# All nine stacking transfers of an image issued by GpSimd, in a grouped convolution on eight cores

## The chip, the cores and the metric

One Trainium2 chip, all 8 of its cores. Each core works on 16 of the 128 images, and no core talks to another. The metric is device microseconds of the slowest core. The kernel before takes 242.04 us, the median of 3 runs (241.37 to 242.62).

## What is computed

A pre-activation convolution layer with a residual: x has the shape (128, 128, 48, 48) in float32. Each image is group-normalised (32 groups of 4 channels, no affine part); its 128 channels are then five sets with a depthwise convolution of their own: 32 centre channels with 3x3 taps and four sets of 24 with five taps in a line (horizontal, vertical, two diagonals). Small matrices mix the results, and x is added.

```
yc  = dwconv(xc, cen_tensor)                     # 32 channels, 3x3
yh, yv, yd1, yd2 = dwconv of 24 channels each, five taps on a line
out_cen  = cen2cen yc + par2cen (yh + yv) + dia2cen (yd1 + yd2)
out_dirs = [cen2dir yc + dir2dir t for t in (yh, yv, yd1, yd2)]
return x + concat([out_cen] + out_dirs)          # of gn(x)
```

## The kernel before, in words

**Tiles.** An image is 128 partitions (channels) of 2304 pixels. It is cut into five chunks, four of ten rows (480 pixels) and one of eight (384): 80 chunks in all, numbered t = 5 m + c for image m. The convolution runs on TensorE. Normalised values are split into two float16 parts, high and low, which lie in `split` (L125), rows padded to a pitch of 50. For the matmul each channel needs four neighbouring partitions that hold high, high and low part (three copies, the fourth slot is empty) and each tile of 32 channels lies in a block of its own along the free dimension: this is `stacked` (L126), three buffers. DMAs from SBUF to SBUF bring `split` into that order (`stack_copy`, L255): three copies (0 and 1 are the high part, 2 the low part), each in three pieces (`PARTS`, L67): piece 0 reads 64 partitions (some 300 KB), pieces 1 and 2 read 32 each (some 150 KB). So an image has nine stacking transfers, 1.8 MB.

**Order of a chunk.** For chunk t TensorE does 36 convolution matmuls (`conv`, L699; nine taps for four tiles), which write `y_ps`, and three chunks later 12 mixing matmuls (`mix`, L724), which write `out_ps`. ScalarE makes the high part of y (`y_hi`, L438), VectorE the low part (`y_lo`, L596) and adds the residual into `images` (`add_residual`, L602). Each engine has its program written out chunk by chunk; semaphores join them. The convolution of the first chunk of an image waits for the whole stack of that image (`wait_stacked`, L222); within a convolution nothing is waited for.

**Work ahead.** While TensorE is at chunk t, ScalarE normalises chunk t + 11 (`NORM_AHEAD`, L80; listed one by one for the first chunks in L79): a float32 copy (`xn_piece`, L420) and the high part (L426). GpSimd subtracts the two for the low part (`low_part`, L361, L371). VectorE takes the statistics of chunk t + 18 (L508), and a short chain of small steps over VectorE, TensorE and ScalarE gives scale and bias of an image. `split` has NR = 2 buffers: before ScalarE writes image m it waits until image m - 2 is stacked (`place_free`, L410).

**Queues.** SP (SyncE) issues, in the order written at L302 to L338: the first loads, the stacking of images 0 and 1, and then for each step t first piece 0 of the three copies of image m, when t is one step after that image's last chunk was normalised; then a store of half an image five steps behind (L284); then a load of half an image 22 chunks ahead (L276). Halves are 30 rows (720 KB) and 18 rows (432 KB). Before a piece SP waits for the image's high part (`hi_made`, L261) or low part (L220), before a store for the additions (`added`, L285). GpSimd issues pieces 1 and 2 of the three copies, six transfers in a row, after the low part of the image's last chunk (`stack_rest`, L383, called at L402 and L406). SP's transfers run on the hardware queue q1, GpSimd's on the software queue q0; code of the engines comes over queues named instruction.

```
for t in range(T + STORE_LAG):                              # SP, L321
    for m in range(2, B):
        if t == normalised_step(m) + 1:
            for copy in range(COPIES):
                stack_copy(sp, m, copy, 0, stack_loaded[m % ER])
    ...store(m, h) when t == NCH * m + HALVES[h][1] + STORE_LAG
    ...load(m, h) when t == max(0, NCH * m - LOAD_AHEAD) + 2 * h
for t in range(3 * NCH, T):                                 # GpSimd, L403
    low_part(t)
    if t % NCH == NCH - 1:
        stack_rest(t // NCH)
```

Of the kernel before, what the change touches and what calls it, by code (L numbers as in the profile page):

```python
# [47 lines left out]
NCH = len(ROWS)  # L48
# [16 lines left out]
COPIES = 3  # L65
SLOTS = 4
PARTS = [(8, 24), (0, 8), (24, 32)]  # L67

XN = 3
XR = 8  # L70
NR, ER = 2, 3
YR, OR = 4, 3
YS = 6
Y_SCALE = 16.0
# [32 lines left out]
def build(nc, x_in, tables_in, out):  # L107
    B = x_in.shape[0]
# [5 lines left out]
    with ctx:  # L114
# [6 lines left out]
        def sem(name):  # L121
            return ctx.enter_context(nc.semaphore(name))
# [63 lines left out]
        first_lo_made = sem("first_lo_made")  # L186
        stack_loaded = [sem(f"stack_loaded{s}") for s in range(ER)]
        first_stacked = [[sem(f"first_stacked{m}_{h}") for h in range(2)] for m in range(2)]
        rest_loaded = [sem(f"rest_loaded{s}") for s in range(ER)]
        y_made = sem("y_made")  # L190
        y_hi_made = sem("y_hi_made")
        y_lo_made = sem("y_lo_made")
# [1 line left out]
        added = sem("added")  # L194
# [16 lines left out]
        def wait(eng, s, count):  # L211
            if count > 0:
                eng.wait_ge(s, count)
# [8 lines left out]
        def wait_stacked(eng, m):  # L222

            if m < 2:
                for h in range(2):
                    eng.wait_ge(first_stacked[m][h], 16 * COPIES)
            else:
                n = m // ER + (1 if m % ER == 2 else 0)
                eng.wait_ge(stack_loaded[m % ER], 16 * COPIES * n)
                eng.wait_ge(rest_loaded[m % ER], 16 * 2 * COPIES * n)  # L230

        def normalised(t):

# [10 lines left out]
        def normalised_step(m):  # L244

            return min(t for t in range(-1, T) if normalised(t + 1) >= NCH * (m + 1))
# [23 lines left out]
        @block.sync  # L270
        def _(sp):
            def half(ap, h):
                first, last = HALVES[h]
                return ap[:, ROW0[first] * HW:(ROW0[last] + ROWS[last]) * HW]

            def load(m, h):  # L276
                if m == XR - 1:
                    wait_low(sp, NCH - 1)
                    sp.wait_ge(first_lo_made, len(VECTOR_LOW))

                wait(sp, stored[m % XR][h], 16 * (m // XR))
                sp.dma_start(half(images[:, m % XR, :], h), half(x_d[m, :, :], h)).then_inc(loaded[m % XR][h], 16)

            def store(m, h):  # L284
                sp.wait_ge(added, NCH * m + HALVES[h][1] + 1)  # L285
                sp.dma_start(half(out_d[m, :, :], h), half(images[:, m % XR, :], h)).then_inc(stored[m % XR][h], 16)

            def stack_first(m, copy, h):

                first, last = HALVES[h]  # L290
                sp.wait_ge(stack_zeroed[m], ZEROED[m])
                if copy < 2:
                    sp.wait_ge(hi_made, NCH * m + last + 1)
                else:
                    for c in range(first, last + 1):
                        wait_low(sp, NCH * m + c)
                a, b = span(first, last)
                b = min(b, SPAN)
                sp.dma_start(stacked[copy:P - SLOTS + copy + 1:SLOTS, m, :, BASE + a:BASE + b],
                             split[:, m, copy // 2, a:b]).then_inc(first_stacked[m][h], 16)  # L300

            for k, (first, last) in enumerate(PIECES):  # L302
                a, b = ROW0[first] * HW, (ROW0[last] + ROWS[last]) * HW
                sp.dma_start(images[:, 0, a:b], x_d[0, :, a:b]).then_inc(first_loaded[k], 16)  # L304
            sp.dma_start(tables[:, :], tables_in).then_inc(tables_loaded, 16)
            for m in (1, 2):
                for h in range(2):
                    load(m, h)
            load(3, 0)
            for copy in range(COPIES):  # L310
                stack_first(0, copy, 0)
            for copy in range(2):
                stack_first(0, copy, 1)
            load(3, 1)
            stack_first(0, 2, 1)
            for h in range(2):
                load(4, h)
            for h in range(2):
                for copy in range(COPIES):
                    stack_first(1, copy, h)  # L320
            for t in range(T + STORE_LAG):  # L321
                for m in range(2, B):
                    if t == normalised_step(m) + 1:
                        for copy in range(COPIES):
                            stack_copy(sp, m, copy, 0, stack_loaded[m % ER])
                for m in range(B - 1):
                    for h in range(2):
                        if t == NCH * m + HALVES[h][1] + STORE_LAG:
                            store(m, h)
                for m in range(LOADED, B):  # L330
                    for h in range(2):
                        if t == max(0, NCH * m - LOAD_AHEAD) + 2 * h:
                            load(m, h)

            for c in range(NCH):
                sp.wait_ge(added, NCH * (B - 1) + c + 1)
                sp.dma_start(pixels(out_d[B - 1, :, :], c),
                             pixels(images[:, (B - 1) % XR, :], c)).then_inc(stored[(B - 1) % XR][0], 16)  # L338

            for s in range(XR):  # L340
                for h in range(2):
                    own = [m for m in range(s, B, XR) if m < B - 1]
                    sp.wait_ge(stored[s][h], 16 * (len(own) + (NCH if s == (B - 1) % XR and h == 0 else 0)))

        @block.gpsimd
        def _(pool):

            for e in (0, 2):
                blocks = slice(VECTOR_ZEROS if e == ER - 1 else 0, TILES)
                nc.gpsimd.memset(stacked[:, e, blocks, :].bitcast(U32), 0).then_inc(stack_zeroed[e], 1)  # L350

            def first_normalise(t):
                m, c = divmod(t, NCH)
                pool.wait_ge(norm_ready, m + 1)
                if t - XN >= NCH:
                    wait_low(pool, t - XN)
                nc.gpsimd.tensor_scalar(xn(t), pixels(images[:, m, :], c),
                                        norm_scale[:, m:m + 1], norm_bias[:, m:m + 1],
                                        ALU.mult, ALU.add).then_inc(first_xn_made, 1)

            def low_part(t):  # L361
                m, c = divmod(t, NCH)


                pool.wait_ge(hi_made, t + 1)
                if t in POOL_XN:
                    pool.wait_ge(first_xn_made, POOL_XN.index(t) + 1)
                elif t in SCALAR_XN:
                    pool.wait_ge(second_xn_made, SCALAR_XN.index(t) + 1)
                at = ROW0[c] * PITCH  # L370
                nc.gpsimd.tensor_tensor(  # L371
                    rows(split[:, m % NR, 1, :], at, ROWS[c]),
                    xn(t).rearrange("p (r w) -> p r w", w=HW),
                    rows(split[:, m % NR, 0, :], at, ROWS[c]), ALU.subtract).then_inc(lo_made, 1)

            def weight_table(j):

                diag = tables[:, T_DIAG:T_DIAG + WIDE]
                diag = bass.AP(tensor=diag.tensor, offset=diag.offset, ap=[diag.ap[0], [0, PASSES], diag.ap[1]])
                nc.gpsimd.tensor_tensor(conv_w16[:, j, :, :], diag, across(tap_part[:, j, :], WIDE),  # L380
                                        ALU.mult).then_inc(weights_made, 1)

            def stack_rest(m):  # L383
                for copy in range(COPIES):
                    for part in (1, 2):
                        stack_copy(pool, m, copy, part, rest_loaded[m % ER])

            for e in range(ER):
                pool.wait_ge(stack_zeroed[e], ZEROED[e])
            for t in (2, 3):  # L390
                first_normalise(t)
            for t in (2, 4):
                low_part(t)
            pool.wait_ge(taps_made, 1)
            for j in range(TILES):
                weight_table(j)
            for m in (1, 2):
                for t in range(NCH * m, NCH * m + 2):
                    first_normalise(t)
                for t in range(NCH * m, NCH * (m + 1)):  # L400
                    low_part(t)
            stack_rest(2)  # L402
            for t in range(3 * NCH, T):  # L403
                low_part(t)
                if t % NCH == NCH - 1:
                    stack_rest(t // NCH)  # L406

        @block.scalar
        def _(act):
# [441 lines left out]
```

## Time and profile before

| | before |
|---|---|
| median of 3 runs | 242.04 us |
| the profiled execution | 241.9 us |
| its span, slowest core (core 5) | 240.0 us |
| spans of the 8 cores | 232.5 to 240.0 us |
| busy: PE, DVE, ACT, POOL | 206.3, 175.8, 160.6, 140.1 us |
| granted TensorE clock, mean of core 5 | 0.998 |
| bytes moved by DMA, core 5 | 68.03 MB, 283 GB/s |

The span runs from the first to the last instruction of the slowest core; the time of the execution has 1.9 us around it. PE is TensorE, PEld its weight loads, DVE is VectorE, ACT ScalarE, POOL GpSimd, SP SyncE (a q behind a name is the engine's sequencer, which issues DMAs). In a timeline each row is a start, a length, an engine, a line, an operation, output <- inputs, shapes, a count, and in brackets the idle time of the engine before it with what ended it; "issue" means that the profile shows nothing that was waited for.

### The profile page before, as it was taken

How to read it: one execution, taken by the hardware profiler on the slowest of the kernel's cores; microseconds unless marked ns; L12 is line 12 of the kernel's file. 1: busy time of each engine (PE TensorE's matmuls, PEld its weight loads, DVE VectorE, ACT ScalarE, POOL GpSimd, SP SyncE). 2: the span in 40 equal slices, each digit the busy share in tenths (PEclk: the TensorE clock that was granted, in tenths of full speed). 3: DMA queues.
4: the chain of work that ended last, by engine and by line, in shares of the span. 5: the costliest groups of instructions: out<-in, count | busy, mean ns of one | idle time of the engine just before them, and what ended most of it. 6: DMA issues, size and time to landing. Idle time of an engine off the chain costs nothing.

```text
span 240.0 us, 9683 instructions; the slowest of 8 cores (232.5 to 240.0 us)
## 1 busy us (share of the span) xinstructions
PE 206.3 (86%) x4130; PEld 164.3 (68%) x4130; DVE 175.8 (73%) x407; ACT 160.6 (67%) x253; POOL 140.1 (58%) x177
## 2 busy tenths in 40 slices
PE   0198869859895999999799897969799999999993
PEld 0055556438593797778668594957669899978991
DVE  4589998874974888978859595876859794545454
ACT  8171977969484887878768685866958888832320
POOL 9465797787633667576655838375573949460000
PEclk9999999999999999999999999999999999999999
DMA  7998994999799599999998998989796857687135
GB/s 150 291 329 274 337 323 155 310 331 342 263 285 350 223 333 357 333 360 322 341 326 295 341 306 318 299 305 329 264 302 236 288 221 275 238 294 286 59 146 197
DMA packets 21930, 68.03 MB, mean 283 GB/s; under 512 B 6016, under 2 KB 7936, under 8 KB 21888
## 3 DMA queue, kind: packets, MB, share of 16 engines
q1 hardware_dynamic: 15168, 54.50, 66.7%
q0 software_dynamic: 6720, 12.91, 16.3%
q8 instruction: 33, 0.54, 0.9%
q14 instruction: 9, 0.07, 0.1%
HBM read 19.05 MB, written 18.87 MB: 158 GB/s over the span
## 4 chain that ended last, share of the span: by engine, by line
PE 74%; DVE 12%; issue 7%; DMA 3%; ACT 2%; SPq 1%; DVEq 0%; ACTq 0%
PE y_ps L718 55%; PE out_ps L731 18%; DVE piece_stats L508 4%; DMA images<-x 3%; DVE y_sb L599 1%; DVE split L591 1%; DVE images L606 1%; ACT split L426 1%; PE stat_ps L742 1%; DVE chan_stats L512 1%; ACT xn_piece L420 1%; SPq L304 1%; ACT y_sb L442 0%; DVE mix_w L643 0%; PE stat_ps L750 0%
## 5 line engine op out<-in xcount | busy, mean ns | idle before, releaser
L718 PE MATMUL y_ps<-stacked,conv_w 128*32 128x480 f16 (+1 forms) x2880 | 175.9, 361 | 11.0 <-issue 10.9
L718 PEld LDWEIGHTS y_ps<-stacked,conv_w 128*32 128x32 f16 x2880 | 122.3, 96 | 35.9 <-issue 15.0
L371 POOL TENSOR_TENSOR split<-xn_piece,split 128x480 f16<-128x480 f32 (+1 forms) x75 | 77.1, 1034 | 62.9 <-ACT split L426 60.9
L442 ACT ACTIVATE y_sb<-y_ps,y_scale 128x480 f16<-128x480 f32 (+1 forms) x80 | 51.5, 643 | 55.3 <-PE y_ps L718 55.3
L599 DVE SCALAR_TENSOR_TENSOR y_sb<-y_ps,y_scale,y_sb 128x480 f16<-128x480 f32 (+1 forms) x80 | 55.4, 692 | 41.7 <-ACT y_sb L442 40.9
L731 PE MATMUL out_ps<-y_sb,mix_w 128*32 128x480 f16 (+1 forms) x960 | 77.4, 358 | 3.4 <-issue 3.2
L426 ACT ACTIVATE split<-images,norm_bias,norm_scale 128x480 f16<-128x480 f32 (+1 forms) x80 | 60.1, 761 | 2.5 <-DVE norm_bias L550 2.5
L420 ACT ACTIVATE xn_piece<-images,norm_bias,norm_scale 128x480 f32<-128x480 f32 (+1 forms) x71 | 53.9, 760 | 2.2 <-DMA stacked<-split 2.2
L508 DVE BATCH_NORM_STATS2 piece_stats<-images 128x6 f32<-128x480 f32 (+1 forms) x80 | 49.3, 630 | 8.0 <-DMA images<-x 8.0
L731 PEld LDWEIGHTS out_ps<-y_sb,mix_w 128*32 128x32 f16 x960 | 46.7, 96 | 11.9 <-issue 4.1
L606 DVE SCALAR_TENSOR_TENSOR images<-out_ps,images 128x480 f32<-128x480 f32 (+1 forms) x80 | 49.9, 627 | 2.2 <-PE out_ps L731 2.2
L265 POOL DMA_DIRECT2D stacked<-split x84 | 45.7, 546 | 2.5 <-issue 0.4
L742 PE MATMUL stat_ps<-chan_stats,tables 128*32 128x1 f32 x128 | 5.6, 173 | 14.5 <-DVE chan_stats L512 14.5
L742 PEld LDWEIGHTS stat_ps<-chan_stats,tables 128*32 128x32 f32 x128 | 5.8, 111 | 16.9 <-issue 10.7
L447 ACT ACTIVATE std<-stat_ps,eps 128x1 f32<-128x1 f32 x16 | 4.0, 250 | 8.8 <-PE stat_ps L750 8.8
L758 PE MATMUL out_ps<-stacked 128*96 128x480 f16 x34 | 9.6, 455 | 0.0
L522 DVE SCALAR_TENSOR_TENSOR spread<-mean_gap,chan_stats 128x1 f32<-128x1 f32 x16 | 9.1, 566 | 0.1
L350 POOL MEMSET stacked<- 128x5212 uint32 (+1 forms) x2 | 7.7, 3898 | 0.3 <-POOLq L841 0.3
L758 PEld LDWEIGHTS out_ps<-stacked 128*96 128x96 f16 x34 | 5.1, 154 | 4.0 <-issue 2.4
L750 PEld LDWEIGHTS stat_ps<-spread,tables 128*32 128x32 f32 x128 | 5.5, 111 | 2.9 <-DVE spread L522 2.4
L750 PE MATMUL stat_ps<-spread,tables 128*32 128x1 f32 x128 | 5.8, 173 | 1.3 <-DVE spread L522 1.3
L528 DVE RECIPROCAL newton<-std 128x1 f32<-128x1 f32 x16 | 2.6, 163 | 5.2 <-ACT std L447 5.1
(40 smaller groups left out, 47.8 us busy)
## 6 DMA issues: line engine op xcount, KB each, us to landing
stacked<-split SPq DMA_DIRECT2D x42, 299.8 KB, 4.0
stacked<-split POOLq DMA_DIRECT2D x84, 149.9 KB, 4.8
images<-x SPq DMA_DIRECT2D x15, 720.0 KB, 9.5
out<-images SPq DMA_DIRECT2D x15, 720.0 KB, 7.6
images<-x SPq DMA_DIRECT2D x16, 432.0 KB, 8.4
out<-images SPq DMA_DIRECT2D x15, 432.0 KB, 7.2
stacked<-split SPq DMA_DIRECT2D x6, 375.0 KB, 4.7
stacked<-split SPq DMA_DIRECT2D x6, 224.5 KB, 3.9
```

Of the source, the lines that this page charges most:

```text
L265: eng.dma_start(stacked[SLOTS * a + copy:SLOTS * (b - 1) + copy + 1:SLOTS, e, :, BASE:BASE + SPAN], split[SLOTS * a:SLOTS * b, n, copy // ...
L371: nc.gpsimd.tensor_tensor(rows(split[:, m % NR, 1, :], at, ROWS[c]), xn(t).rearrange("p (r w) -> p r w", w=HW), rows(split[:, m % NR, 0, : ...
L420: return nc.scalar.activation(xn(t), pixels(images[:, m % XR, :], c), ACT.Identity, bias=norm_bias[:, m % 4:m % 4 + 1], scale=norm_scale[: ...
L426: nc.scalar.activation(rows(split[:, m % NR, 0, :], ROW0[c] * PITCH, ROWS[c]), px.rearrange("p (r w) -> p r w", w=HW), ACT.Identity, bias= ...
L442: nc.scalar.activation(y_sb[:, t % YS, 0, 0:n], y_ps[:, t % YR, 0:n], ACT.Identity, scale=y_scale[:, 0:1]).then_inc(y_hi_made, 1)
L508: nc.vector.bn_stats(piece_stats[:, m % 2, c, :], pixels(images[:, s, :], c)).then_inc(stats_made, 1)
L599: nc.vector.scalar_tensor_tensor(y_sb[:, t % YS, 1, 0:n], y_ps[:, t % YR, 0:n], y_scale[:, 0:1], y_sb[:, t % YS, 0, 0:n], ALU.mult, ALU.su ...
L606: nc.vector.scalar_tensor_tensor(px, out_ps[:, t % OR, 0:ROWS[c] * HW], 1.0 / Y_SCALE, px, ALU.mult, ALU.add).then_inc(added, 1)
L718: mm = nc.tensor.matmul(y_ps[WIDE * j:WIDE * (j + 1), t % YR, 0:ROWS[c] * HW], conv_w16[:, j, k, :], rows(stacked[:, m % ER, j, :], BASE + ...
L731: mm = nc.tensor.matmul(out_ps[own, t % OR, 0:n], mix_w16[:, w, own], y_sb[:, t % YS, y, 0:n], start=(k == 0), stop=(k == 2))
L742: mm = nc.tensor.matmul(stat_ps[own, 2 * (m % 2):2 * (m % 2) + 1], group_mean[:, own], chan_stats[:, m % 2, 0:1], start=True, stop=True)
L758: nc.tensor.matmul(out_ps[0:96, 0, 0:TILES * 120], stacked[:, ER - 1, 0, 0:96], stacked[:, ER - 1, :, 0:120], start=True, stop=True)
```

## The change

From image 2 on all nine stacking transfers of an image are issued by GpSimd, on one semaphore per buffer. They are no longer issued in one burst: the three pieces of copy 0 go out before the low part of the next image's first chunk, those of copy 1 before its second chunk's, those of copy 2 before its third chunk's; for the last image all nine go out at the end. SP issues only loads and stores (and the stacking of images 0 and 1); a load gets a wait for `added` at t - 5 - h. `split` has three buffers instead of two, so ScalarE waits for image m - 3 to be stacked, and VectorE clears the gaps of one more buffer at the start.

```
-NR, ER = 2, 3
+NR, ER = 3, 3
...
-        rest_loaded = [sem(f"rest_loaded{s}") for s in range(ER)]
...
                 n = m // ER + (1 if m % ER == 2 else 0)
-                eng.wait_ge(stack_loaded[m % ER], 16 * COPIES * n)
-                eng.wait_ge(rest_loaded[m % ER], 16 * 2 * COPIES * n)
+                eng.wait_ge(stack_loaded[m % ER], 16 * len(PARTS) * COPIES * n)
...
             for t in range(T + STORE_LAG):
-                for m in range(2, B):
-                    if t == normalised_step(m) + 1:
-                        for copy in range(COPIES):
-                            stack_copy(sp, m, copy, 0, stack_loaded[m % ER])
...
                         if t == max(0, NCH * m - LOAD_AHEAD) + 2 * h:
+                            wait(sp, added, t - 5 - h)
                             load(m, h)
...
-            def stack_rest(m):
-                for copy in range(COPIES):
-                    for part in (1, 2):
-                        stack_copy(pool, m, copy, part, rest_loaded[m % ER])
+            def stack(m, copy):
+                for part in range(len(PARTS)):
+                    stack_copy(pool, m, copy, part, stack_loaded[m % ER])
...
-            stack_rest(2)
             for t in range(3 * NCH, T):
+                if t % NCH < COPIES:
+                    stack(t // NCH - 1, t % NCH)
                 low_part(t)
-                if t % NCH == NCH - 1:
-                    stack_rest(t // NCH)
+            for copy in range(COPIES):
+                stack(B - 1, copy)
```

## Rows read from the trace of the kernel before

**Rows 1.** The page, parts 1, 3 and 6: busy time, two queues, one kind of transfer.
```profile
PE 206.3 (86%) x4130; PEld 164.3 (68%) x4130; DVE 175.8 (73%) x407; ACT 160.6 (67%) x253; POOL 140.1 (58%) x177
...
q1 hardware_dynamic: 15168, 54.50, 66.7%
...
q8 instruction: 33, 0.54, 0.9%
...
stacked<-split SPq DMA_DIRECT2D x42, 299.8 KB, 4.0
```

**Rows 2.** The table of waits: who for whom, us in total, times, longest.
```profile
PE y_ps L718 <- issue: 10.9, 7, 2.6
...
PE out_ps L731 <- issue: 3.2, 2, 1.9
...
ACT xn_piece L420 <- DMA stacked<-split: 2.2, 1, 2.2
```

**Rows 3.** Timeline of PE, the first chunk of image 8.
```profile
131.17 0.64 PE L718 MATMUL y_ps<-stacked,conv_w 128*32 128x480 f16 x6
132.88 0.80 PE L718 MATMUL y_ps<-stacked,conv_w 128*32 128x480 f16 x12 [1.07 <-issue]
```

**Rows 4.** Stretches: two waits' ends; image 13, unbroken. Columns: us, PE, PEld, DVE, ACT, POOL, clock, DMA, GB/s.
```profile
119.89:132.88 12.99, 11.92 (x250) 9.56 (x251) 9.87 (x24) 9.96 (x16) 7.46 (x10) 1.00 0.95 316
...
198.34:210.10 11.76, 11.76 (x247) 11.46 (x241) 6.21 (x10) 9.68 (x16) 8.18 (x12) 1.00 0.72 261
```

**Rows 5.** DMA queues from 117.2 to 118.6: packets, MB, share.
```profile
q1 hardware_dynamic: 107, 0.53, 97.4%
q8 instruction: 1, 0.02, 4.8%
```

**Rows 6.** Timeline of PE, where the two longest waits end.
```profile
52.42 0.81 PE L718 MATMUL y_ps<-stacked,conv_w 128*32 128x480 f16 x12 [2.56 <-issue]
...
76.08 0.80 PE L718 MATMUL y_ps<-stacked,conv_w 128*32 128x480 f16 x10 [2.56 <-issue]
```

**Rows 7.** Timeline of VectorE, 66 to 82 us.
```profile
75.66 0.66 DVE L508 BATCH_NORM_STATS2 piece_stats<-images 128x6 f32<-128x480 f32 x1 [3.36 <-DMA images<-x]
```

**Rows 8.** Waits of the SP queue: us in total, times, longest.
```profile
SPq L261 <- ACT split L426: 86.1, 14, 8.9
```

**Rows 9.** Timeline of the SP queue, 60 to 65 us.
```profile
60.41 1.83 SPq L265 DMA_DIRECT2D stacked<-split  x3
...
63.67 0.91 SPq L282 DMA_DIRECT2D images<-x  x1
```

**Rows 10.** Timelines around image 6: ScalarE, GpSimd, then PE's first matmul of it.
```profile
91.26 0.69 ACT L426 ACTIVATE split<-images,norm_bias,norm_scale 128x384 f16<-128x384 f32 x1
...
96.27 0.78 ACT L426 ACTIVATE split<-images,norm_bias,norm_scale 128x480 f16<-128x480 f32 x1
...
92.03 0.89 POOL L371 TENSOR_TENSOR split<-xn_piece,split 128x384 f16<-128x384 f32 x1 [1.18 <-ACT split L426]
92.86 0.57 POOL L265 DMA_DIRECT2D stacked<-split  x1
...
104.60 0.43 PE L718 MATMUL y_ps<-stacked,conv_w 128*32 128x480 f16 x3
```

**Rows 11.** GpSimd's pieces: all 84, then the bursts at 92 to 96 and 61 to 65.
```profile
L265 POOL DMA_DIRECT2D stacked<-split x84: 537/537/745, 39.9 to 213.6; - x84
...
DMA to landing us min/median/max: 3.0/4.8/9.7
...
DMA to landing us min/median/max: 3.9/4.8/6.5
...
DMA to landing us min/median/max: 3.8/5.6/9.7
```

**Rows 12.** The low parts on GpSimd: ns min/median/max, first and last start, forms.
```profile
L371 POOL TENSOR_TENSOR split<-xn_piece,split x75: 885/1067/1086, 25.5 to 209.9; 128x480 f16<-128x480 f32 x60, 128x384 f16<-128x384 f32 x15
```

**Rows 13.** Timeline of VectorE, the first 10 us.
```profile
0.91 0.31 DVE L648 MEMSET split<- 128x96 uint32 x2 [0.91 <-PEq L841]
...
3.60 1.28 DVE L508 BATCH_NORM_STATS2 piece_stats<-images 128x6 f32<-128x480 f32 x2 [1.03 <-DMA images<-x]
```

## The prediction

> **What bounds the kernel now.** I read the page first: TensorE (PE) is busy 206.3 of 240.0 us [rows 1], so the end is set by its start, its own work and its waits. An image that runs without a wait takes 11.76 us [rows 4]; what can be gained is what PE waits for. The table of waits gives most of them no cause: 10.9 us before convolution matmuls and 3.2 us before mixing ones, nine waits, 14.1 us [rows 2]. They are not one thing. **(1)** The wait of 2.56 us that ends at 52.42 [rows 6] is for image 2's stack: ScalarE waits 2.2 us for a stacking transfer that the table names [rows 2], and the ends coincide. **(2)** The wait of 2.56 us that ends at 76.08 [rows 6] stands beside VectorE's wait for a load, 3.36 us up to 75.66 [rows 7]: the statistics of that piece come before the spread that PE needs half a microsecond later. **(3)** The other seven, 9.0 us together, mostly come in the middle of a convolution, after 6 of its 36 matmuls [rows 3], where the program has no wait at all. Between two of them PE issues 250 matmuls and 251 weight loads [rows 4]. The instruction queue moves 33 packets, 0.54 MB [rows 1], so some 16 KB each, for 8,260 matmuls and weight loads: one packet holds about 250 instructions, and an image is two packets. One such packet runs between 117.2 and 118.6, shortly before PE goes on at 119.89 [rows 4], while the SP queue fills 97.4% of the DMA time [rows 5]. So these are waits for code that arrives late behind bulk transfers; the stretch around it has a DMA share of 0.95, the image without a wait 0.72 [rows 4].
>
> The SP queue carries 54.50 MB [rows 1], of which the 42 large stacking pieces are 42 x 299.8 KB = 12.6 MB. SP waits 86.1 us in 14 times for ScalarE's last high part ahead of them [rows 8], and loads and stores stand behind that wait: load 7 goes out at 63.67, after pieces issued at 60.41 [rows 9].
>
> **The change, part by part.** The sum is made against the profiled execution, 241.9 us (span 240.0 and 1.9 around it), 0.1 below the median shown, 242.04.
>
> *Loads and stores leave earlier.* SP no longer waits for ScalarE; it waits for the additions, as each store did. The new wait before a load asks for a count that the store ahead of it has already waited for, so nothing new is queued behind it. A load moves forward by up to the 8.9 us of the longest wait removed [rows 8]. Load 7 is the one that VectorE wants 3.36 us earlier [rows 7], so wait (2) loses its reason; code may still be late there. Bounds 0 and -2.56; I take -2.0, as the shift is larger than the delay.
>
> *Image 2's stack.* Today GpSimd issues six pieces at once; now the low copy goes out after two chunks of image 3, some 5 us later, but with no 0.9 MB ahead on SP's queue and only its own 0.6 MB. The six pieces of a burst land 3.8 to 9.7 us after issue [rows 11]. With the slowest figure kept, 5 us later is +5; with the fastest, wait (1) goes: -2.56. I take -0.5, since halving the bytes in the burst should bring the landing near the low end.
>
> *Code waits (3), 9.0 us.* The bytes per image don't change, so these need not go. But today 0.9 MB of pieces, then 0.86 MB, then 1.44 MB stand in one line on SP's queue; afterwards the pieces stand in another, in three portions. Bounds: all go, -9.0, or three more images get one of the mean 1.3, +3.9. I take -3.5, nearer the middle, because the image without a wait shows what a lighter queue does, yet the share stays near 0.95 while loads last. The Trainium skill (Runtime: NRT & Kernel Launch, Instruction fetch mechanics) says that instructions are refilled in 16 KiB blocks and that crossing a block is mostly hidden; the size agrees with the 33 packets, the hiding does not agree with rows 3 and 5. By the page this term would be 0 and the sum 242.1.
>
> *Stacks arrive later in every image.* This is the price. For image 6 [rows 10]: the last high part ends at 91.95 and its low part at 92.92. Three issues at 0.57: 94.6. Low part, 1.07 [rows 12]: 95.7. Three issues: 97.4 (ScalarE has the next high part at 97.05). Low part: 98.5. The last three issues start at 98.5, 99.1 and 99.6. PE starts image 6 at 104.60, so the last piece has 5.0 us to land. Landing takes 3.0 to 9.7 with a median of 4.8 over 84 pieces, 3.9/4.8/6.5 in this image's burst [rows 11]. The last portion is 0.6 MB, what four of the six old pieces carried, so just above that median: I take 5.5, 0.5 late. Seven chunks lie between the high part and the start that needs it, with another image start among them, so two images share a delay: 0.25 us x 11 images (5 to 15) = +2.75. Bounds: 0 at 3.9; at 9.7 it is 4.7 late, 2.35 x 11 = +26.
>
> *GpSimd.* 42 more issues: 24 us more busy time. Per image 4 x 1.07 + 0.89 + 9 x 0.57 = 10.3 us of 11.76 [rows 4, 10, 12]: it still fits, and the low parts wait for ScalarE as before. Without that cover the added 1.7 us per image would show. The issue of a 64-row piece by GpSimd is in no row; 537 to 745 ns for every piece of 32 rows [rows 11] is nearest; twice that is the upper bound (a rival below).
>
> *Third split buffer.* ScalarE no longer waits for the stack of two images back: its one wait, 2.2 us [rows 2], goes, hidden behind PE's wait (1). One more clearing by VectorE, 0.16 us [rows 13], lies before its wait of 1.03 us for the first load; without that cover it would cost 0.16.
>
> **Sum:** -2.0 - 0.5 - 3.5 + 2.75 = -3.25: 241.9 - 3.3 = **238.6 us**.
>
> **Rivals.** *A, slower: the low copy lands late in every image.* Loads and stores of 1.44 MB now start just when the last portion is issued, and the two queues share the same engines. For it: the burst beside the large transfers of 61 to 65 us landed up to 9.7 us after issue [rows 11]. Against it: that was the sixth piece of a burst, the new one is the third. At 8.1 us, half-way between the slowest pieces of the two bursts, it is 3.1 late: 1.55 x 11 = +17; PE standing at the image's start gives the code time to arrive, -9.0, and the loads still gain 2.5: 247.4 us. It decides once the last piece needs more than 6.1 us: 1.1 late, 0.55 per image, 6.0 in all, what the other terms give. *B, no change: the code waits stay.* Bytes and engines are the same, so 9.0 us remain, and loads (-2.5) and late stacks (+2.75) cancel: 242.2 us. For it: the DMA share of 0.95 [rows 4]. Against it: SP's wait of 86.1 us [rows 8] is real and does delay a load that PE feels [rows 6, 7]. The Trainium skill (DMA: Bandwidth & Descriptors, Rules for kernel authors) says that spreading transfers over issuers gives no bandwidth, since all run on the same 16 engines; the share of the two queues in these rows does not contradict it. *C, slower: GpSimd becomes the bound.* If a 64-row piece takes twice 0.57, an image needs 12.0 us there, over the 11.76 of PE, and the low copy is 1.7 later still, 2.2 in all: 1.1 x 11 + 0.24 x 11 - 9.0 - 2.5 = +3.2: 245.1 us. Against it: all issues take the same 537 ns, whatever stands before them.
>
> **How the numbers follow.** The forecast has 0.52, A 0.23, B 0.20, C 0.05. What this kernel's measurement can tell from no change is about 0.5%, 1.2 us. Faster: 0.52 and 0.04 of B, 0.56. Same: 0.14 of B. Slower: A, C and 0.02 of B, 0.30. The forecast's own range is 234 (code waits gone but for 1.1 us) to 240.8. The range adds B and A up to its price: 234 to 248. Left out are the rest of A and a gain of all waits at once.
>
> **What would show it.** Right: VectorE's wait for a load near 75 is gone and SP has no wait for ScalarE; the waits of PE without a cause sum to some 6 us less, those for stacks to 2 or 3 us more; GpSimd's busy time is near 164 us. A shows as waits of PE at each image's start that name a stacking transfer, with landing times over 6 us for the third piece. B shows as the same nine waits two code packets apart. C shows as GpSimd idle time near zero while loads last, and issues over 1 us. The forecast is wrong if waits for stacks exceed 6 us in all, or if the code waits keep their 9 us.

## The result and the profile after

The changed kernel takes 261.97 us, the median of 4 runs (257.95 to 263.56); beside it the kernel before takes 242.33 us (4 runs, 241.37 to 243.02). The ratio is 1.0721, 95% interval 1.0579 to 1.0863: **slower by 7.2%**, where 238.6 was forecast and the range ended at 248. Two of the four runs (263.56 and 262.41) were in a slower state of the chip; the ratio, like those below, leaves such runs out. The profiled execution takes 261.52 us, its slowest core (core 4) a span of 259.6, against 240.0 before.

The page, parts 1 to 4 and 6: busy time; PE's busy share and its granted clock, in tenths, in 40 slices; queues (packets, MB, share); the chain that ended last; DMA issues with the median us to landing.

```profile
PE 212.4 (82%) x4130; PEld 163.0 (63%) x4130; DVE 178.1 (69%) x408; ACT 160.5 (62%) x253; POOL 161.2 (62%) x219
...
PE   0098878809999299699959699798969999999994
...
PEclk9999999977999989799999999799999999999999
...
q1 hardware_dynamic: 11808, 41.61, 48.8%
q0 software_dynamic: 10080, 25.80, 27.2%
...
PE 43%; DMA 22%; DVE 11%; issue 9%; POOL 8%; ACT 5%; SPq 0%; DVEq 0%; POOLq 0%; ACTq 0%
...
stacked<-split POOLq DMA_DIRECT2D x42, 299.8 KB, 2.9
stacked<-split POOLq DMA_DIRECT2D x84, 149.9 KB, 4.0
```

The pieces have left SP's queue [rows 1], and their median landing is no worse than before (2.9 and 4.0 us against 4.0 and 4.8): a median over all pieces hides what decides. PE is busy 6.1 us longer than in [rows 1] with the same 4130 matmuls, and idle 13.5 us longer (47.2 against 33.7).

The table of waits (us in total, times, longest):

```profile
PE y_ps L713 <- DMA stacked<-split: 24.1, 9, 7.9
...
DVE piece_stats L503 <- DMA images<-x: 5.8, 4, 2.2
...
PE out_ps L726 <- issue: 2.1, 1, 2.1
```

What answers to [rows 2] has changed places: the waits without a cause fell from 14.1 us in nine to 2.1 in one, and nine waits for a stacking transfer, 24.1 us, came instead, all at the first chunk of an image. 7.9 of them are image 2's, 16.2 those of images 4 to 11. The other cores show the same: their waits for stacks come to 17.5 to 25.6 us.

Around image 8, the timelines of the SP queue, of GpSimd and of PE:

```profile
139.22 0.34 SPq L284 DMA_DIRECT2D out<-images  x1
139.67 0.37 SPq L280 DMA_DIRECT2D images<-x  x1
```

```profile
135.24 1.62 POOL L263 DMA_DIRECT2D stacked<-split  x3
139.32 1.06 POOL L366 TENSOR_TENSOR split<-xn_piece,split 128x480 f16<-128x480 f32 x1 [2.46 <-ACT split L421]
140.33 1.62 POOL L263 DMA_DIRECT2D stacked<-split  x3
```

```profile
135.07 2.06 PE L713 MATMUL y_ps<-stacked,conv_w 128*32 128x480 f16 x36 [2.62 <-DMA stacked<-split]
...
149.50 2.06 PE L713 MATMUL y_ps<-stacked,conv_w 128*32 128x480 f16 x36 [2.22 <-DMA stacked<-split]
```

A store and a load, 720 KB each, go out on SP's queue at 139.22 and 139.67; the low copy's three pieces (the third *portion*, as the three pieces of one copy are called from here on) follow on GpSimd's queue from 140.33. What the queues then move, first from 141 to 144, then from 144.5 to 147 (packets, MB, share of the 16 engines):

```profile
q1 hardware_dynamic: 147, 0.75, 100.6%
q0 software_dynamic: 4, 0.01, 1.2%
```

```profile
q0 software_dynamic: 227, 0.58, 58.3%
q1 hardware_dynamic: 97, 0.37, 37.1%
```

For 3 us the pieces get 4 packets of 151; then their 0.58 MB run. The landing of these three (min/median/max), and of the three of image 13, when no load is left:

```profile
DMA to landing us min/median/max: 6.2/6.2/8.0
```

```profile
DMA to landing us min/median/max: 3.7/4.0/4.9
```

The last one, issued at 141.41, lands at 149.46, and PE starts image 8 at 149.50. Its two fellows have landed by 147.1; its own last packets then stand behind the smaller store and load, issued at 144.19 and 144.63, for from 147 to 148.5 the queues move

```profile
q1 hardware_dynamic: 181, 0.57, 94.0%
q0 software_dynamic: 10, 0.02, 6.2%
```

There is also a loop. Between the second and third portion GpSimd does the low part of the next image's second chunk, and that waited 2.46 us for ScalarE, whose pace hangs on PE; PE had just started image 7 late by 2.62 us. So a late image delays the third portion of the next: its last issue comes 9.7 us after the last high part here and 13.5 for image 5 (84.09 to 97.6), where I had worked out 7.6.

### The profile page after: what moved, and what is told of

It is laid out like the page before. It is cut to its first block, busy times and chain, and to the rows that moved or that the text cites. A ratio compares the mean times of both kernels' runs of the same rounds, so it can differ in the third digit from the quotient of the medians.

```text
span 259.6 us, 9688 instructions; the slowest of 8 cores (251.1 to 259.6 us)
## 1 busy us (share of the span) xinstructions
PE 212.4 (82%) x4130; PEld 163.0 (63%) x4130; DVE 178.1 (69%) x408; ACT 160.5 (62%) x253; POOL 161.2 (62%) x219
## 4 chain that ended last, share of the span: by engine, by line
PE 43%; DMA 22%; DVE 11%; issue 9%; POOL 8%; ACT 5%; SPq 0%; DVEq 0%; POOLq 0%; ACTq 0%
PE y_ps L713 33%; DMA stacked<-split 19%; PE out_ps L726 9%; POOL stacked L263 6%; DVE piece_stats L503 4%; DMA images<-x 3%; POOL split L366 2%; ACT split L421 2%; ACT xn_piece L415 1%; ACT y_sb L437 1%; DVE y_sb L594 1%; DVE split L586 1%; DVE images L601 1%; SPq L302 0%; DVE chan_stats L507 0%
## 5 line engine op out<-in xcount | busy, mean ns | idle before, releaser
L713 PE MATMUL y_ps<-stacked,conv_w 128*32 128x480 f16 (+1 forms) x2880 | 173.0, 370 | 24.1 <-DMA stacked<-split 24.1
L713 PEld LDWEIGHTS y_ps<-stacked,conv_w 128*32 128x32 f16 x2880 | 115.8, 98 | 54.5 <-DMA stacked<-split 28.3
L726 PE MATMUL out_ps<-y_sb,mix_w 128*32 128x480 f16 (+1 forms) x960 | 71.1, 363 | 2.2 <-issue 2.1
L263 POOL DMA_DIRECT2D stacked<-split x126 | 68.1, 544 | 0.4
L726 PEld LDWEIGHTS out_ps<-y_sb,mix_w 128*32 128x32 f16 x960 | 43.1, 98 | 11.8 <-issue 4.7
L737 PE MATMUL stat_ps<-chan_stats,tables 128*32 128x1 f32 x128 | 4.6, 173 | 16.0 <-DVE chan_stats L507 15.9
L517 DVE SCALAR_TENSOR_TENSOR spread<-mean_gap,chan_stats 128x1 f32<-128x1 f32 x16 | 10.8, 672 | 0.1
L745 PEld LDWEIGHTS stat_ps<-spread,tables 128*32 128x32 f32 x128 | 4.2, 110 | 4.3 <-DVE spread L517 3.7
L352 POOL TENSOR_SCALAR images<-images,norm_scale,norm_bias 128x480 f32<-128x480 f32 x2 | 2.3, 1176 | 6.8 <-DVE norm_bias L545 6.8
```

The costliest lines, as they stand in the source:

```text
L263: eng.dma_start(stacked[SLOTS * a + copy:SLOTS * (b - 1) + copy + 1:SLOTS, e, :, BASE:BASE + SPAN], split[SLOTS * a:SLOTS * b, n, copy // ...
L517: nc.vector.scalar_tensor_tensor(spread[:, :], mean_gap[:, :], mean_gap[:, :], chan_stats[:, m % 2, 1:2], ALU.mult, ALU.add).then_inc(spre ...
L713: mm = nc.tensor.matmul(y_ps[WIDE * j:WIDE * (j + 1), t % YR, 0:ROWS[c] * HW], conv_w16[:, j, k, :], rows(stacked[:, m % ER, j, :], BASE + ...
L726: mm = nc.tensor.matmul(out_ps[own, t % OR, 0:n], mix_w16[:, w, own], y_sb[:, t % YS, y, 0:n], start=(k == 0), stop=(k == 2))
```

## Experiments

The "before" of each comparison ran on the same chip as its kernel.

**1. One burst.** The nine pieces of an image go out together after its last low part:

```
             for t in range(3 * NCH, T):
-                if t % NCH < COPIES:
-                    stack(t // NCH - 1, t % NCH)
                 low_part(t)
+                if t % NCH == NCH - 1:
+                    for copy in range(COPIES):
+                        stack(t // NCH, copy)
```

(image 2's burst goes ahead of the loop, and the nine at the end go.)

> The changed kernel with one thing undone: GpSimd issues all nine pieces of an image in a row, right after the low part of its last chunk, and not three per chunk. Theory S (the spreading is the cost: the third portion goes out only after the low parts of two chunks of the next image, which follow TensorE): the last piece goes out 6 us after the last high part instead of 7 to 10, lands 6 to 7 us later, and the time is back at 240 to 247 us. Theory Q (the software queue is the cost: nine pieces on it land late whenever they are issued): the waits of TensorE for stacks stay over 15 us and the time stays over 254 us.

Measured: 247.28 us (246.19 to 248.92), ratio 1.0216 (1.0139 to 1.0294). The waits of its slowest core, core 1:

```profile
PE y_ps L714 <- DMA stacked<-split: 9.3, 4, 6.5
...
PE y_ps L714 <- issue: 4.9, 3, 1.9
```

So over two thirds of the loss came with the spreading; the rest did not. Image 2 still waits 6.48 us, though its nine pieces are issued from 39.6 to 44.4, and 4.9 us without a cause are back.

**2. Piece 0 back on SP, the six others spread two per chunk.**

```
+                for m in range(2, B):
+                    if t == normalised_step(m) + 1:
+                        for copy in range(COPIES):
+                            stack_copy(sp, m, copy, 0, stack_loaded[m % ER])
...
-                for part in range(len(PARTS)):
-                    stack_copy(pool, m, copy, part, stack_loaded[m % ER])
+                for part in (1, 2):
+                    stack_copy(pool, m, copy, part, rest_loaded[m % ER])
```

> The changed kernel with the other thing undone: piece 0 of each copy is on SyncE's queue as before the change, and GpSimd still spreads its other six pieces, two per chunk. Theory S: the last piece goes out about 6.5 us after the last high part or later and TensorE still waits for stacks at most image starts: 248 to 260 us. Theory Q: with the software queue relieved of half its bytes the waits go, 240 to 246 us.

Measured: 254.62 us (250.95 to 255.55), ratio 1.0514 (1.0423 to 1.0604). The waits of its slowest core, core 2:

```profile
PE y_ps L719 <- issue: 15.0, 7, 3.9
```

Two semaphores are waited for here, as in the kernel before, and the profile names no cause; but 14.4 of the 15.0 us stand at the first chunk of images 2, 4, 5, 6, 8 and 9, where PE goes on 0.1 us after the image's last piece has landed. So GpSimd's share of the work is not the price: with its old 140 us busy and six pieces the spread portions still land too late, from image 4 to 11 with a store issued 1.7 us and a load 1.0 to 1.3 us ahead of the last piece.

**3. Stores, and the loads behind them, two chunks later.**

```
-                sp.wait_ge(added, NCH * m + HALVES[h][1] + 1)
+                sp.wait_ge(added, NCH * m + HALVES[h][1] + 3)
```

> The changed kernel, but SyncE lets each store, and the load behind it, wait for two more chunks to be added, so that the large store and load no longer go out together with the third portion of pieces. If the long landing of that portion (8 us) is a meeting with those 1.44 MB: it lands within 6 us, the waits for stacks fall by half and the time falls to 250 to 256 us. If it is the software queue's own pace, or the lateness of the issue alone: 259 to 265 us, landing unchanged.

Measured: 241.74 us (240.84 to 243.91, 10 runs), ratio 1.0008 (0.9965 to 1.0051). The same portions at the same places, and the whole loss is gone. The waits of core 5, and its queues from 48 to 52:

```profile
PE y_ps L713 <- DMA stacked<-split: 9.2, 4, 6.8
```

```profile
q1 hardware_dynamic: 146, 0.75, 90.0%
...
q0 software_dynamic: 11, 0.01, 0.9%
```

6.80 of the 9.2 us are image 2's. There the third portion (47.33 to 48.4) still stands behind a store and a load (46.78 and 47.18): again 11 packets against 146. From image 6 on no image waits: their last pieces land 3.0 to 5.6 us after issue, against 6.9 to 10.5 for images 4 to 11 of the changed kernel.

**4. Light stores.** The changed kernel stores only 16 of the 128 channels of images 0 to 14, so that the output of 112 channels is left out; the loads stay.

```
-                sp.dma_start(half(out_d[m, :, :], h), half(images[:, m % XR, :], h))
+                sp.dma_start(half(out_d[m, :, :], h)[0:16, :], half(images[0:16, m % XR, :], h))
```

> The changed kernel with its stores cut to 16 of the 128 channels (images 0 to 14; that part of the output is left out), so that 0.09 MB and not 0.72 MB go out ahead of the large load that stands before the third portion. Theory O (a portion issued behind a large store and load waits until these have moved, whichever queue it is on): the last piece lands about 2 us earlier, 5 to 6.5 us after its issue instead of 8, waits for stacks fall to a third of their 24 us, 235 to 246 us. Rival (the software queue has its own slow pace, whatever stands on the other): landing stays near 8 us and the time over 256 us.

Measured: 246.82 us (2 runs), beside 241.73 for the kernel before. The waits for stacks fall to 12.9 us in seven (core 2), the landing of the last pieces of images 4 to 11 to 5.6 to 7.8 us. The time lies just above theory O's range, and the waits fell to half, not to a third. Without seven eighths of the stores' bytes about half of these waits and a quarter of the loss remain; the load ahead of the portion is still there.

**5. Statistics, normalisation and loads two chunks further ahead.**

```
-NORM_AHEAD = 11
+NORM_AHEAD = 13
...
-STATS_AHEAD = 18
+STATS_AHEAD = 20
...
-LOAD_AHEAD = 22
+LOAD_AHEAD = 24
```

> The changed kernel with normalising, statistics and loads two chunks further ahead of the convolution (13, 20 and 24 instead of 11, 18 and 22): all nine pieces go out 4.9 us earlier against the convolution that needs them, still behind the same transfers. If the loss is only that the last piece lands 1 to 3 us after its image could start: the waits from image 5 on go, the wait of image 2 (7.9 us) stays, 240 to 248 us. If the lateness grows by itself (a wait of TensorE delays the high parts that the third portion stands behind): the same, as the loop has slack then. If the DMA total is what binds: over 254 us.

Measured: 240.45 us (239.29 to 241.95, 10 runs), ratio 0.9961 (0.9925 to 0.9997). The last pieces still take long (image 8: issued at 122.5, landed at 131.7), but PE comes for them at 134.78. One wait for a stack is left that matters, image 2's 3.70 us. The loss needs both the late landing and the short lead, though this run also moves the loads against the pieces (here a store stands 4.9 and a load 2.5 us ahead of the last piece, in the changed kernel 2.2 and 1.7).

**6. The third split buffer alone**, on the kernel before.

```
-NR, ER = 2, 3
+NR, ER = 3, 3
```

> The kernel before the change with a third split buffer alone. Theory S and theory Q: nothing that TensorE waits for depends on it, 240 to 244 us. The rival that the third buffer itself costs (ScalarE runs ahead, other addresses in SBUF): over 246 us.

Measured: 241.74 us (238.87 to 243.86, 10 runs), ratio 1.0054 (0.9959 to 1.0149): no difference that these runs tell from none.

**7. Later stores and image 2's pieces in one burst**; experiment 3 and this:

```
+            for copy in range(COPIES):
+                stack(2, copy)
             for t in range(3 * NCH, T):
-                if t % NCH < COPIES:
+                if t % NCH < COPIES and t >= 4 * NCH:
```

> The changed kernel with stores and loads two chunks later, and image 2 alone stacked in one burst. Without the burst image 2 waited 6.8 us and the granted clock stood at half for 6.8 us after it, as its third portion went out just behind the first large store and load. Theory O: the burst is out before these, the wait of image 2 falls to 0 to 2 us and the clock stays at 1.0: 232 to 237 us, faster than both kernels. Rival (image 2 waits because its pieces share the engines with the loads of images 5 and 6 in any order): the wait stays over 5 us, 240 to 243 us.

Measured: 236.50 us (235.21 to 239.55, 6 runs), ratio 0.9772 (0.9717 to 0.9827): **faster than both kernels**. The waits of its slowest core, core 2:

```profile
PE y_ps L715 <- DMA stacked<-split: 2.1, 2, 1.1
...
PE y_ps L715 <- issue: 0.6, 1, 0.6
```

**8. Later stores and a burst for every image**; experiments 1 and 3 together, with both diffs.

> All nine pieces of every image in one burst on GpSimd's queue, and stores and loads two chunks later. Theory O: nothing large stands before the burst, stacks land within 7 us of the last issue, no waits for stacks: 232 to 238 us. Theory S as it was put first (the spreading costs, not what stands before the pieces): no better than the burst alone, 246 to 249 us.

Measured: 241.86 us (12 runs), ratio 1.0026 (0.9975 to 1.0077): **a miss**, as what experiments 1 and 3 had gained did not add up. On core 5 there are four waits for stacks, 4.1 us, and the landing over all pieces (min/median/max) is

```profile
DMA to landing us min/median/max: 2.4/6.2/11.9
```

where experiment 7 has a median of 4.5. Image 8's nine pieces go out from 117.0 to 121.9, after a large store and load at 113.7 and 114.2, and the last lands at 130.2. In experiment 7 that pair is issued at 113.4 and 113.8, the three portions follow from 116.4 to 122.8, and the last piece lands at 127.9. In both, the smaller store and load go out in the midst of the nine (118.25 and 119.09 here, 117.63 and 118.47 there). The large pair already lands later here, 5.8 and 8.2 us after issue against 4.3 and 7.1, so at least part of the delay is there before the burst begins; where it starts, these runs do not show. The burst helps where nothing large is issued near it, as for image 2 in experiment 7.

**9. Image 2's burst alone**, without the later stores.

```
+            for copy in range(COPIES):
+                stack(2, copy)
             for t in range(3 * NCH, T):
-                if t % NCH < COPIES:
+                if t % NCH < COPIES and t >= 4 * NCH:
```

> The changed kernel with one part undone: image 2's nine pieces go out in one burst again, all later images as in the change, stores and loads where the change has them. Theory O (in every image the third portion stands behind the store and the load that SP issues just ahead of it, whichever image came first): image 2's wait of 7.9 us and the half clock after it go, some 8 to 11 us, but the waits at images 4 to 11 stay, 1 to 5 us each: 249 to 257 us, with waits for stacks of 8 us or more. Rival F (image 2's late start sets everything after it late, since the high parts, the low parts and so the third portions follow TensorE's progress; once it is gone the later images are on time): 235 to 243 us, waits for stacks under 3 us.

Measured: 259.20 us (257.64 to 260.99, 4 runs), ratio 1.0679 (1.0610 to 1.0749). Theory O missed, by 2 us above its range: image 2's wait did not go, and so this run does not put rival F to the test either. Experiment 3 does: image 2 waits 6.80 us there too, and yet no image waits from image 6 on, so a late image 2 alone does not make the later ones late. How much of their waits would go with an image 2 in time, and the stores where the change has them, no run shows. Image 2 in this kernel (core 4): the waits, the SP queue, GpSimd, the landing of the nine, and PE's start:

```profile
PE y_ps L715 <- DMA stacked<-split: 22.4, 10, 6.5
```

```profile
43.30 0.35 SPq L284 DMA_DIRECT2D out<-images  x1
43.69 0.46 SPq L280 DMA_DIRECT2D images<-x  x1
```

```profile
40.88 4.43 POOL L263 DMA_DIRECT2D stacked<-split  x8
45.72 0.54 POOL L263 DMA_DIRECT2D stacked<-split  x1 [0.41 <-issue]
```

```profile
DMA to landing us min/median/max: 2.6/7.4/11.3
```

```profile
57.02 3.79 PE L715 MATMUL y_ps<-stacked,conv_w 128*32 128x480 f16 x36 [6.46 <-DMA stacked<-split]
```

And the same burst in experiment 7 (core 2), whose one difference is the later store: the SP queue, GpSimd, the landing.

```profile
48.91 0.35 SPq L284 DMA_DIRECT2D out<-images  x1
```

```profile
40.27 4.44 POOL L263 DMA_DIRECT2D stacked<-split  x8
45.11 0.54 POOL L263 DMA_DIRECT2D stacked<-split  x1 [0.40 <-issue]
```

```profile
DMA to landing us min/median/max: 2.5/3.0/4.4
```

Issued 0.6 us apart in the two kernels' own time, the nine pieces land after 7.4 us (median) with a store and a load in their midst and after 3.0 with none. The four kernels make a square:

| ratio to before | image 2 in three portions | image 2 in one burst |
|---|---|---|
| stores as in the change | 1.0721 | 1.0679 |
| stores two chunks later | 1.0008 | 0.9772 |

The burst is worth nothing that these intervals tell apart where the store still comes in between, and 2.4% where it doesn't.

**10. The kernel before with later stores**; the diff of experiment 3.

> The kernel before with one thing changed: stores, and the loads behind them, wait for two more chunks of additions; the stacking pieces stay where they were, on both queues. Theory Q (the waits of TensorE without a cause come from the large pieces, stores and loads standing in one line on SP's queue, and moving the pieces to GpSimd's queue took them away): most of the waits without a cause stay, and SP's large pieces, which now stand behind a store that waits longer, land later: 241 to 250 us. Rival T (the moment of the stores alone made the difference): waits without a cause under 4 us in all, 234 to 238 us.

Measured: 241.25 us (239.68 to 245.53, 10 runs), ratio 0.9959 (0.9923 to 0.9996). The waits of core 2:

```profile
PE y_ps L718 <- issue: 7.5, 7, 2.2
PE out_ps L731 <- issue: 1.0, 1, 1.0
```

8.5 us are left, of which 3.3 stand at the first chunk of images 2 and 5; so 5.2 us are waits inside a chunk. Of these 1.76 stand where the forecast's wait (2) stood, before matmul 6 of chunk 18:

```profile
74.42 0.80 PE L718 MATMUL y_ps<-stacked,conv_w 128*32 128x480 f16 x10 [1.76 <-issue]
```

That leaves 3.4 us to set against the 9.0 of the forecast's (3). As a mean of the eight cores, the waits inside a chunk without a cause, wait (2)'s place included, are 5.9 us in the kernel before, 2.4 here, 1.8 in the changed kernel and none in experiment 3. The time is what theory Q expected, but more than half of these waits went with the stores' timing alone, though the total is not as low as T wanted. How the rest divides between the pieces' queue and their times isn't settled.

**11. Experiment 7 with all work two chunks further ahead**; the diffs of experiments 7 and 5.

> The fastest version so far (stores two chunks later, image 2's pieces in one burst, the rest as in the change) with statistics, normalisation and loads also two chunks further ahead. Theory O: the last piece of each image gets some 5 us more to land, so the stack waits left (1.1 us in that version) go, and nothing else changes: 233 to 236.5 us. Rival E (the work ahead competes with the first images, whose loads and normalisation now stand in front of TensorE's own steps): the start takes 2 to 4 us longer, 237 to 241 us.

Measured: 237.44 us (236.75 to 238.32, 6 runs), ratio 0.9785 (0.9745 to 0.9826): the same ratio as experiment 7, so its last stack waits were not worth what theory O gave for them. 1.7 us of stack waits remain here, at images 3 and 4. The time lies in rival E's range, but not for E's reason as far as the profile shows: image 2 starts at 50.2 us, against 51.7 in experiment 7.

## Why the prediction was wrong

**The step that failed is "Stacks arrive later in every image".** Its mechanism, a last piece that lands after PE wants it, was right and its landing time mis-sized: I took 5.5 us for the last piece, "just above that median", because the portion carries 0.6 MB. The last pieces of images 4 to 11 take 6.9 to 10.5 us. The kernel before had shown as much: the median of [rows 11] is over all pieces, but the slowest piece of each of its 14 bursts, the one that PE would wait for, landed 6.2 to 9.7 us after issue. Not the bytes of the portion decide but what was issued ahead of it on the other queue: 1.44 MB of store and load, which the change puts there, since SP no longer waits for ScalarE. Experiment 3 moves only these and takes the loss away; experiments 7 and 9 show it at one burst. The issue was late as well, by the loop above (9.7 us and more after the high part, where 7.6 was worked out); how the 16.2 us divide between the two, no run separates. The term measured 16.2 us where it had +2.75 (its upper bound was +26). Rival A named this collision and priced it at +17, with a chance of 0.23; its sum of 247.4 stayed short mainly because it had image 2 as a gain and the clock not at all. I argued against it that the 9.7 us of [rows 11] belonged to the sixth piece of a burst; the same group's row was the one nearest to the new place, beside large transfers, and should have carried the value.

By its other steps:

- **Image 2's stack, -0.5:** wrong in sign, +5.3 (2.56 to 7.87). The step counted on "no 0.9 MB ahead on SP's queue". PE, the SP queue and GpSimd at image 2:

```profile
58.86 1.39 PE L713 MATMUL y_ps<-stacked,conv_w 128*32 128x480 f16 x12 [7.87 <-DMA stacked<-split]
```

```profile
47.85 0.34 SPq L284 DMA_DIRECT2D out<-images  x1
48.24 0.88 SPq L280 DMA_DIRECT2D images<-x  x1
```

```profile
48.38 1.62 POOL L263 DMA_DIRECT2D stacked<-split  x3
```

  A store and a load go out just ahead of the last portion, whose last piece, issued at 49.5, lands at 58.8.
- **Loads and stores leave earlier, -2.0:** it happened, and it was the harm. SP has no wait for ScalarE any more from image 2 on, VectorE's wait for loads fell from 3.36 us [rows 7] to 2.2 at most, and PE's wait (2) is gone. By its place, though, wait (2) belongs with the code waits (3): it stands before matmul 6 of a convolution, where the program waits for nothing, and waits without a cause come at that very matmul in experiments 7, 8 and 10 too (0.6, 0.2 and 1.8 us). So the runs do not show that the earlier loads took it away. But what leaves earlier stands ahead of the stacks.
- **Code waits (3), -3.5:** more than forecast on the slowest core, 9.0 to 2.1 us; the mean of the eight cores fell by 3.0 without wait (2)'s place (4.8 to 1.8). In experiment 3, without the long waits of every image, no core has any; so that they went is not only because PE stands at the image's start.
- **GpSimd:** right. It is busy 161.2 us (164 forecast), an issue takes 517 to 720 ns with 64 rows as with 32, and rival C falls. **Third split buffer:** no cost that experiment 6 can tell from none (ratio 0.996 to 1.015).
- **Two images share a delay:** the loop through ScalarE was left out, by which a late start delays the next image's issue.
- **A term that was not in the sum:** the clock, below.

The account: 5.3 (image 2) + 16.2 (images 4 to 11) + 6.1 (PE's longer busy time) - 6.9 (code waits) - 2.6 (wait (2)) = 18.1 of the 19.6 us between the two spans; 1.4 of the rest is the longer wait for the first statistics (14.5 to 15.9 us in the tables of waits).

The Trainium skill (DMA: Bandwidth & Descriptors, Queues, rings and completion order) says that an engine takes turns between the queues that have work for it, packet by packet. If the pieces were already with the engines, they would by that have shared the time from 141 to 144; the 4 packets against 147 do not agree with it. Whether they were there yet, no run shows.

## What to carry to other kernels

A transfer moved to another queue is not moved away from what was issued before it: look at what goes out in the last microseconds ahead of it on every queue, and take its landing time from the row with that neighbour, not from a median. Removing a wait from a queue lets all that stood behind it go earlier, and the question is then what it overtakes. Place bulk transfers by the deadline of the small ones: here a wait for two more additions, and image 2's stack in one burst before the first store, turned a loss of 7.2% into a gain of 2.3%.

## What the runs showed of the hardware

**Order of service.** Pieces issued on q0 behind a store and a load on q1 move next to nothing until these are nearly through: 4 of 151 packets in 3 us in the changed kernel, 11 against 146 in 4 us in experiment 3. Then they run, for a while ahead of what q1 was given later (227 packets to 97 from 144.5 to 147), but not to the end (10 packets to 181 from 147 to 148.5). Whether the engines hold them or GpSimd's side hands them over late, no run here shows.

**The clock after a wait.** Two stretches of the changed kernel (us, busy time of PE, PEld, DVE, ACT and POOL, granted clock, DMA share, GB/s):

```profile
55.40:62.30 6.90, 3.44 (x36) 1.37 (x40) 0.26 (x1) 0.33 (x1) 4.39 (x8) 0.51 0.86 320
...
89.60:93.00 3.40, 3.39 (x36) 1.42 (x40) 0.00 (x0) 0.00 (x0) 0.00 (x0) 0.50 0.45 172
```

The granted clock is at its lower level, 1.2 GHz, for 6.8 us during and after image 2's wait of 7.87 us, and for 3.4 us each at images 4, 5 and 9, after waits of 4.75, 2.37 and 2.45 us; in [rows 4] it is 1.00. The first chunk of such an image takes 4.0 to 4.1 us, of the others 2.46. Not every wait brings it: after 2.62 us (image 7) and 2.22 us (image 8) the clock stays at 2.4 GHz. The four make up PE's 6.1 us of extra busy time as far as the rows tell: 17 us at the lower level, of which 13.7 with PE at work, half of it lost, is 6.9. The Trainium skill (TensorE: Matmul & The Clock Gate, HAM oscillation — how this bites in real kernels) describes waits for a DMA after which the next tile begins at the lower clock; image 4 agrees, with 4.1 us for its first chunk. A wait for data can thus cost more than its own length.
